# Two additions per tile of x on VectorE in place of GpSimd, and new queue orders

**Profile.** The page is one execution under the profiler, slowest core; times in us unless marked ns, Lnnn a source line. Parts: engine busy times, 40 slices in busy tenths (PEclk is TensorE's granted clock), DMA queues, the critical chain, the costliest instruction groups (busy, mean ns, idle before and its releaser), DMA issues.

```text
span 1572.4 us, 32126 instructions; the slowest of 8 cores (1556.7 to 1572.8 us)
## 1 busy us (share of the span) xinstructions
PE 1477.6 (94%) x9699; PEld 966.8 (61%) x9856; DVE 1115.3 (71%) x1839; ACT 857.9 (55%) x1423; POOL 752.4 (48%) x488
## 2 busy tenths in 40 slices
PE   3795999999999999999999999999999999999983
PEld 2563666666666666666666666666666666666631
DVE  4985767776777776677677667767766776766875
ACT  3544555455665555565555556565555655555555
POOL 2445454455545454554545455454545444454650
PEclk9998999999999999999999999999999999999997
DMA  6675323223232313322231333223132322323212
GB/s 188 187 159 72 94 67 95 55 81 95 88 87 69 95 49 87 95 88 82 74 94 45 92 90 93 79 77 87 49 95 89 94 70 86 80 56 95 68 54 67
DMA packets 137353, 136.30 MB, mean 87 GB/s; under 512 B 82400, under 2 KB 115168, under 8 KB 137184
## 3 DMA queue, kind: packets, MB, share of 16 engines
q1 hardware_dynamic: 135104, 134.24, 30.9%
q10 hardware_dynamic: 2080, 0.01, 0.1%
HBM read 81.80 MB, written 33.56 MB: 73 GB/s over the span
## 4 chain that ended last, share of the span: by engine, by line
PE 88%; DMA 3%; DVE 3%; issue 3%; ACT 2%; SPq 1%; DVEq 0%; POOL 0%; ACTq 0%; POOLq 0%
PE G L517 35%; PE PX L557 20%; PE M L576 13%; PE PY L557 10%; PE PZ L557 5%; PE G L495 3%; PE G L503 2%; DMA qw<-qT 1%; DMA Z<-wbT 1%; DMA R<-wbT 1%; DVE U L809 0%; ACT junk L1233 0%; DMA qT<-q 0%; DVE Z L759 0%; DVE wbl L843 0%
## 5 line engine op out<-in xcount | busy, mean ns | idle before, releaser
L576 PE MATMUL M<-qw,qT 128*128 128x512 bf16 x937 | 230.2, 383 | 37.7 <-DMA qT<-q 33.1
L1172 ACT ACTIVATE h<-G,omlbb,oml 128x256 f32<-128x256 f32 x251 | 136.7, 559 | 202.4 <-PE G L517 196.3
L342 POOL TENSOR_TENSOR Z<-R,bcr 128x1024 f32<-128x1024 f32 x64 | 153.1, 2392 | 191.7 <-DMA R<-x 188.2
L517 PE MATMUL G<-xl,wbh 128*128 128x256 bf16 x1736 | 225.0, 273 | 0.0
L517 PE MATMUL G<-xh,wbl 128*128 128x256 bf16 x1736 | 225.0, 273 | 0.0
L517 PE MATMUL G<-xh,wbh 128*128 128x256 bf16 x1736 | 225.0, 273 | 0.0
L355 POOL TENSOR_TENSOR hlA<-h,hhA 128x512 bf16<-128x512 f32 x96 | 118.4, 1234 | 204.4 <-ACT hhA L1182 204.4
L517 PEld LDWEIGHTS G<-xh,wbh 128*128 128x128 bf16 x1736 | 169.9, 98 | 64.9
L700 DVE TENSOR_TENSOR_SCAN h<-lam,carry,h 128x256 f32<-128x256 f32 x248 | 199.5, 819 | 1.7 <-issue 1.1
L800 DVE SCALAR_TENSOR_TENSOR U<-M,stat,csr 128x512 f32<-128x512 f32 x128 | 92.9, 743 | 137.0 <-PE M L576 137.0
L576 PEld LDWEIGHTS M<-qw,qT 128*128 128x128 bf16 x1024 | 100.8, 99 | 143.9 <-issue 38.0
(11 more groups left out here) (154 smaller groups left out, 2512.8 us busy)
## 6 DMA issues: line engine op xcount, KB each, us to landing
R<-x SPq DMA_DIRECT2D x64, 512.0 KB, 4.2
y<-U SPq DMA_DIRECT2D x64, 512.0 KB, 3.2
xst<-xT SPq DMA_DIRECT2D x31, 1024.0 KB, 6.6
U<-rhsT SPq DMA_DIRECT2D x6, 512.0 KB, 6.3
Z<-wbT SPq DMA_DIRECT2D x8, 256.0 KB, 10.3
qw<-wcT SPq DMA_DIRECT2D x4, 512.0 KB, 11.0
R<-wbT SPq DMA_DIRECT2D x6, 256.0 KB, 6.2
xst<-xT SPq DMA_DIRECT2D x8, 128.0 KB, 7.4
```

The lines of the kernel that those rows point to most:

```text
L342: e.tensor_tensor(Z[n % 4][:], R[n % 3][:], bcr[:], OP.add).then_inc(S["g_xc"], 1)
L517: ins = e.matmul(bk[:, 0:CT], w[:, k * D + j * 128:k * D + (j + 1) * 128], x[:, k * CT:(k + 1) * CT], start=(i == 0), stop=(i == 23))
L576: ins = e.matmul(M[half][:, 0:512], qT[n % 2][:, k * 128:(k + 1) * 128], qw[:, k * D + half * 512:k * D + (half + 1) * 512], start=(k == 0 ...
L1172: e.activation(h[:, j * CT:(j + 1) * CT], bk[:, 0:CT], AF.Identity, bias=omlbb[:, j:j + 1], scale=oml[:, j:j + 1]).then_inc(S["a_v"], 1)
```

**Timings so far.**

| | before |
|---|---|
| median of 3 runs, us | 1574.9 (1573.2 to 1634.7) |
| profiled execution, us | 1574.95 |
| its span, slowest core, us | 1572.8 (all cores: 1556.7 to 1572.8) |
| TensorE matmul busy | 1477.6 us, 94% |
| VectorE busy | 1115.3 us, 71% |
| ScalarE busy | 857.9 us, 55% |
| GpSimd busy | 752.4 us, 48% |

**Task.**

```python
# x: (8, 8192, 1024) fp32
lam    = sigmoid(log_lambda_raw)
values = (1 - lam) * (x @ Wb.T + bb)
h[t]   = lam * h[t-1] + values[t]            # recurrence over 8192 steps
z      = h @ Wc.T + bc + x
x1     = layernorm(x + layernorm(z) * gamma + beta)
# int8 product: rows of x1 and columns of rhs are rounded by absmax scales
q, s   = round(x1 / s), absmax(x1) / 127
x2     = (q @ round(rhs / t)) * s * t
out    = layernorm(x1 + x2)
```

**Modification.**

`x_bc` and `x_beta`, unchanged in what they compute, are issued by VectorE. Their semaphores are renamed from g_xc, g_xb to v_xc, v_xb. The subtraction for the low part of weight block B11 moves to VectorE too. The orders on all queues (loads, GpSimd, TensorE, VectorE, ScalarE) are new throughout; of these the diff keeps the steady loops and VectorE's head around `scales` and its tail.

```diff
-ON_GPSIMD = ('B11', 'B21')
+ON_GPSIMD = ('B21',)
...
         def prog_gpsimd(e):
-            def x_bc(n):
...
-                e.tensor_tensor(Z[n % 4][:], R[n % 3][:], bcr[:], OP.add).then_inc(S["g_xc"], 1)
-
-            def x_beta(n):
...
-                e.tensor_tensor(R[n % 3][:], R[n % 3][:], bet[:], OP.add).then_inc(S["g_xb"], 1)
...
             for k in range(2, NP - 2):
-                x_bc(2 * k)
                 low(k, "S2")
                 low(k, "S1")
                 sum4(k)
-                x_beta(2 * k)
-                x_bc(2 * k + 1)
-                x_beta(2 * k + 1)
+                low(k, "A22")
+                low(k, "S4")
+                low(k + 1, "A11")
                 sum3(k + 1)
-                low(k + 1, "A11")
-                low(k, "S4")
+                low(k + 1, "S3")
                 sum1(k + 1)
                 low(k + 1, "A12")
-                low(k + 1, "S3")
                 sum2(k + 1)
-                low(k + 1, "A22")
...
         def prog_tensor(e):
...
                 third(2 * k, 0)
+                product(k + 1, 4)
                 group(k + 2, 6)
-                product(k + 1, 4)
+                product(k + 1, 5)
+                group(k + 2, 7)
                 third(2 * k, 1)
-                group(k + 2, 7)
-                product(k + 1, 5)
+                product(k + 1, 6)
+                begin(k + 3)
                 third(2 * k + 1, 0)
-                begin(k + 3)
+                begun(k + 3)
                 third(2 * k + 1, 1)
-                begun(k + 3)
-                product(k + 1, 6)
                 group(k + 3, 1)
...
         def prog_vector(e):
+            def x_bc(n):
+
+                e.wait_ge(S[f"d_r{n % 3}"], 16 * (n // 3 + 1))
+                if n == 0:
+                    e.wait_ge(S["d_bc"], 16)
+                if n >= 4:
+                    e.wait_ge(S["v_r2"], n - 3)
+                elif n >= 2:
+                    e.wait_ge(S["wh_T3"], n - 1)
+                    e.wait_ge(S["wl_T3"], n - 1)
+                    e.wait_ge(S["v_rq"], n + 1)
+                e.tensor_tensor(Z[n % 4][:], R[n % 3][:], bcr[:], OP.add).then_inc(S["v_xc"], 1)
+
+            def x_beta(n):
+                e.wait_ge(S["v_xc"], n + 1)
+                if n == 0:
+                    e.wait_ge(S["d_beta"], 16)
+                e.tensor_tensor(R[n % 3][:], R[n % 3][:], bet[:], OP.add).then_inc(S["v_xb"], 1)
```

More of the change, by code:

```diff
@@ L263, in prog_sync @@
             load_xt(1)
-            load_rhs(0)
+            load_row(bet, 1, "d_beta")
+            load_rhs(1)
             load_row(bcr, 2, "d_bc")
-            load_rhs(1)
+            load_rhs(2)
             load_x(0)
-            load_rhs(2)
-            load_row(bet, 1, "d_beta")
             load_rhs(3)
+            load_rhs(4)
             load_x(1)
-            load_rhs(4)
             load_xt(2)
+            load_row(gam, 0, "d_gamma")
+            load_rhs(5)
             turn_rhs(0)
-            load_row(gam, 0, "d_gamma")
+            load_x(2)
             turn_rhs(1)
-            load_rhs(5)
-            load_x(2)
             turn_rhs(2)
+            load_rhs(6)
             turn_rhs(3)
-            load_rhs(6)
             load_rhs(7)
             turn_rhs(4)
-            load_xt(3)
             turn_rhs(5)
             turn_rhs(6)
+            scales_out()
             load_x(3)
-            load_x(4)
-            scales_out()
+            load_xt(3)
+            scales_in()
             turn_rhs(7)
             turn_q(0)
-            scales_in()
             turn_q(1)
+            load_xt(4)
+            load_x(4)
             store_y(0)
[L295 to L303, removed]
-                store_y(2 * k + 1)
+            for k in range(0, NP - 5):
+                store_y(2 * k + 1)
+                load_x(2 * k + 5)
+                turn_q(2 * k + 2)
+                load_x(2 * k + 6)
+                turn_q(2 * k + 3)
+                store_y(2 * k + 2)
+                load_xt(k + 5)
+            store_y(2 * NP - 9)
+            load_x(2 * NP - 5)
             turn_q(2 * NP - 8)
-            load_x(2 * NP - 5)
             load_x(2 * NP - 4)
@@ L405, in prog_gpsimd @@
             wc_low("B21", 0)
-            wc_low("B11", 0)
-            wc_low("B11", 1)
             wc_low("B21", 1)
+            low(0, "A11")
             sum3(0)
-            low(0, "A11")
             low(0, "S3")
             sum1(0)
+            sum2(0)
             low(0, "A12")
-            sum2(0)
-            x_bc(0)
             low(0, "S2")
             low(0, "S1")
+            sum4(0)
             low(0, "A22")
-            sum4(0)
-            x_bc(1)
-            x_beta(0)
             low(0, "S4")
-            low(1, "A11")
             sum3(1)
-            x_bc(2)
             low(1, "S3")
@@ L428, in prog_gpsimd @@
             sum2(1)
+            low(1, "A11")
+            low(1, "S1")
             low(1, "A12")
-            low(1, "S1")
             low(1, "S2")
-            x_beta(1)
+            low(1, "A22")
             sum4(1)
             low(1, "S4")
-            low(1, "A22")
-            x_bc(3)
-            x_beta(2)
             sum3(2)
@@ L601, in prog_tensor @@
             group(1, 2)
+            group(1, 3)
+            group(1, 4)
             product(0, 1)
-            group(1, 3)
+            group(1, 5)
             product(0, 2)
-            group(1, 4)
+            group(1, 6)
             product(0, 3)
-            group(1, 5)
+            group(1, 7)
             product(0, 4)
-            group(1, 6)
+            begin(2)
             product(0, 5)
[L611 to L614, removed]
             begun(2)
             group(2, 1)
+            product(0, 6)
             group(2, 2)
+            product(1, 0)
             group(2, 3)
@@ L901, in prog_vector @@
             low_wb(0, 0)
+            low_x0(0)
+            wc_low("B11", 0)
+            low_x0(1)
             low_wb(1, 0)
+            wc_low("B22", 0)
+            low_x0(2)
+            one_less()
+            low_x0(3)
             low_wb(2, 0)
             low_wb(3, 0)
-            low_x0(0)
-            wc_low("B22", 0)
             low_wb(4, 0)
[L908 to L911, removed]
             low_wb(5, 0)
+            wc_sum("T1", 0)
             low_x0(4)
+            low_x0(5)
             low_wb(6, 0)
-            low_x0(5)
+            wc_sum("T3", 0)
+            low_wb(7, 0)
             low_x0(6)
-            wc_sum("T1", 0)
-            wc_sum("T3", 0)
+            low_wb(0, 1)
             wc_low("T1", 0)
-            low_wb(7, 0)
             low_x0(7)
+            wc_low("B11", 1)
             wc_sum("T2", 0)
+            scan(0, 0)
             wc_sum("T4", 0)
-            low_wb(0, 1)
-            wc_low("T3", 0)
[L926 to L931, removed]
+            low_wb(1, 1)
+            low_wb(2, 1)
+            wc_sum("T1", 1)
+            wc_sum("T3", 1)
+            scan(0, 1)
+            wc_low("T3", 0)
+            scan(0, 2)
             low_wb(3, 1)
-            scan(0, 1)
+            low_wb(4, 1)
+            scan(0, 3)
             wc_low("T1", 1)
+            low_wb(5, 1)
             wc_sum("T2", 1)
[L936 to L941, removed]
             low_wb(6, 1)
-            wc_low("T3", 1)
+            rhs_max(0)
             low_wb(7, 1)
@@ L947, in prog_vector @@
             scan(0, 5)
+            rhs_round(0)
             low_x(1, 0)
+            keep(0, 0)
             low_x(1, 1)
             scan(0, 6)
+            scan(0, 7)
+            wc_low("T2", 0)
+            rhs_max(1)
+            rhs_max(2)
+            wc_low("T4", 0)
+            scan(1, 0)
             wc_sum("T4", 1)
[L952 to L955, removed]
+            wc_low("T3", 1)
+            x_bc(0)
+            wc_low("T2", 1)
@@ L956, in prog_vector @@
+            scan(1, 1)
             keep(0, 1)
             evict(0, 0)
-            rhs_round(0)
-            scan(1, 0)
+            rhs_max(3)
             evict(0, 1)
-            scan(1, 1)
-            rhs_max(2)
             scan(1, 2)
+            wc_low("T4", 1)
             rhs_round(1)
-            wc_low("T4", 1)
+            rhs_max(4)
+            x_bc(1)
+            evict(0, 2)
             scan(1, 3)
+            rhs_round(2)
+            scan(1, 4)
             keep(1, 0)
-            evict(0, 2)
@@ L969, in prog_vector @@
-            rhs_max(3)
             evict(0, 3)
-            rhs_max(4)
-            evict(0, 4)
[L973 to L977, removed]
+            low_x(2, 0)
+            rhs_round(3)
+            scan(1, 5)
+            low_x(2, 1)
+            scan(1, 6)
+            rhs_round(4)
+            scan(1, 7)
+            evict(0, 4)
             rhs_max(5)
-            rhs_round(4)
+            x_beta(0)
             evict(0, 5)
+            mean1(0)
@@ L981, in prog_vector @@
+            rhs_max(6)
             evict(0, 6)
-            low_x(2, 0)
             rhs_round(5)
-            low_x(2, 1)
```

(314 more changed lines are left out.)

150 lines of the change are left out of this document (61 added, 89 removed).

**After the run.** The kernel now needs 2.1% more time.

| | before | after |
|---|---|---|
| median, us | 1575.6 | 1608.7 |
| ratio, 95% interval | | 1.0212 (1.0189 to 1.0236) |
| span of the slowest core, us | 1572.8 | 1605.2 |
| span of the fastest core, us | 1556.7 | 1600.8 |
| TensorE busy, us | 1477.6 (94%) | 1490.3 (93%) |

The change costs 33 us, 2.1%, far outside the noise; whether it is more than 2% stays open, since the interval holds that value. Some executions of every kernel here have the cores of one die at a lower clock and take longer (1634.7 us in one of four before, 1778.3 in one of four after); the medians of three or more executions count them, while ratios, intervals and profiles don't. First the page's slices of the kernel after; TensorE's clock is nearly as before.

What follows compares the result with a forecast made beforehand. TensorE was taken to bound the kernel where the change acts. The terms summed as 1574.9 + 0 (steady loop) + 0 (head) + 3 (tail) = 1578 us, 8 times in 10 between 1567 and 1596.

Steps and rivals of the forecast that it cites:

- The step that failed: Steady loop: TensorE has no wait to shorten, about 18% of VectorE stays free; 0 us if evictions come in time.
- The way named to the other side: Steady loop: an eviction waits behind an addition, TensorE stops 1.22 us in some 28 pairs, 34 us; over 2% slower 0.10.
- The additions' price: On VectorE: 128 additions of two fp32 tiles at 1.22 us each add 156 us.
- The head: Before the scales: about 8.5 us more VectorE work, offset by steps the new order puts behind them; 0 us, give or take 4.
- The tail: Between the last evictions: an x_bc and two x_beta in VectorE's queue, up to 3 x 1.22 = 3.7 us, 3 taken.
- The bound on a gain: At both ends: a gain above 2% needs 31 us, more than the two idle spells together give; chance 0.03.

**Why the prediction was wrong.**

The prediction forecast 1578 us (1567 to 1596), no change. Measured were 1608.7 us, 1.0212 (1.0189 to 1.0236) times the 1575.6 of before. **The main cause is the new order of VectorE's steady loop together with GpSimd's work in the same microseconds.** Two VectorE steps (`low_x`) make the low part of the next chunk of x, and the new order puts another step between them (`resid3`, an addition behind the third product), all three behind the chunk's last scan. In each pair of tiles TensorE's matmuls on that low part (`begun`) wait 1.2 us for the second low_x, 35.3 us in 30 waits where it was 0.8. With the two low_x put back side by side, ahead of resid3, the kernel took 1583.4 us; with VectorE's order kept and GpSimd's `sum1`, which the same scan releases, held until both low_x were made, 1570.2 us. Moving only the additions, in the old orders, took 1579.4 us.

- **The step that failed: the steady loop costs "0 us, if evictions still come in time behind the longer queue", since TensorE has no wait there and about 18% of VectorE stays free.** The free share was real (VectorE was 76% busy from 220 to 800 us, even less than the 82% forecast), and it was beside the point. What decides is the time from the end of a chunk's last group to the second low_x: TensorE has 7.8 us of other work there, VectorE's chain took 8.4 us in one period and about 9 in most. The new order in the diff and the old durations of about 1.2 us a step would have given about 6.5 us and so no wait; that is what the chain took when GpSimd was held back. What tipped it was the slowing: resid3 at 2.2 to 2.3 us and low_x at 1946 ns in the mean. The prediction put no price on VectorE and GpSimd steps that run side by side, though the kernel before showed one: its rounding step took 2.78 us beside a GpSimd addition and 0.69 us away from it.
- **The way named to the other side** (one addition's time lost in each pair, because an eviction waits in VectorE's queue, 1612 us) came within 4 us of the time, but a slowdown of over 2% got a chance of 0.10 only, and the way named the wrong pair: evictions behind an addition, where it was low_x behind resid3. That it came out at nearly the same time per pair, 1.22 us against 1.2, is luck. No addition stands in that chain; leaving out beta's 64 additions left the time at 1607.7 us.
- **The additions' price**, 1.22 us each and 156 us in all, held: 78.2 + 79.7 = 157.9 us. But VectorE's busy time rose by only 84 us (1115.3 to 1199.6), as other steps got faster once GpSimd's additions were gone: the rounding step alone went from 1621 to 703 ns, 59 us, and the copies of the scan's last column from 708 to 217 ns, 31 us, while low_x gave back 46 us by falling beside GpSimd's sums.
- **The head, 0 us give or take 4**, held in its size on the slowest core, and not in its reason. The first third product starts at 155.6 us, before at 156.5. The scales of the quantised weights were expected at about the same time; they came at 113.9 us instead of 132.5. The 18.6 us went into the DMA legs behind them: the chain of waits of the kernel after, start and duration, reads

```profile
117.31 10.17 DMA csrow<-csc
...
127.96 24.10 DMA qw<-qT
```

  since the order puts the last turn of the weights behind the scales' way out and in (10.2 us), and it then took 24.1 us where it had taken 17.8. Why it took longer was not tried. On the four cores that had been the fastest, TensorE's wait for the first turned tile of q grew from 9.4 to 9.9 us before to 18.8 to 21.8 after.
- **The tail, +3 us** for additions between the last evictions, does not show: TensorE's waits that the profile names there fell from 21.7 to 17.6 us.
- **The bound on a gain** was read too low. The prediction said that TensorE's idle time at the two ends is less than 31 us; 15.4 and 8.5 us are, but the last 32 us of the kernel before hold 22 us more. Nothing hung on it.

The Trainium skill bears on the slowing, page "SBUF — State Buffer". By its section "Who interferes with whom", a VectorE instruction with two SBUF inputs contends with a GpSimd instruction that reads SBUF; by its section "SBUF: two separate sides", whichever starts first has the shared ports for the whole instruction. The trace agrees with the first: low_x took 1946 ns in the mean beside GpSimd's sums and 1219 ns when `sum1` was held back, GpSimd's low(A) parts 1911 ns against 1234 before, and the third product's eviction, which reads PSUM, kept its time (741 ns, 743 before). The rows of one period fit the second, with low_x at 1.22 us while the `sum1` beside it took 2.34 and the resid3 behind it 2.29; no run tests it alone.

**What to carry to other kernels.**

Where one engine is busy all the time, judge a new order of another engine's queue by the deadlines inside the loop (what the busy engine does between the event and its need, against the sum of the steps queued in between, at the durations they have beside other engines' work) and not by the share of time that stays free: here a 76% busy VectorE lost 1.2 us per pair, and an 80% busy one (466 of 580 us) lost none. When work is moved between VectorE and GpSimd, look at which steps will then run at the same time (here the steps with two inputs from SBUF, and the rounding step), above all where one engine's step releases the other's: the last scan released GpSimd's sums just as VectorE began a chain with a deadline. Holding back the engine with time to spare can be a cheap cure: 1608.7 to 1570.2 us for one wait.

**What the hardware showed that was not expected.**

- Where a row of VectorE steps ran beside a row of GpSimd steps, both came out about equally long: 1.2 to 1.3 us steps of either became 1.9 to 2.3 us on both (resid3 2.29, GpSimd's sums 2.34 and 2.25). A VectorE step could also keep its 1.22 us while the GpSimd step beside it took 2.34 (a low_x) or 2.12 (an x_beta, with `sum1` held back). The mean of a group hides this, since only the steps that overlap are hit: low_x ranged from 1201 to 2115 ns.
- Taking 128 additions of 2.4 to 2.5 us (316 us) off GpSimd lowered its busy time by 220 us only, and adding 158 us to VectorE raised its by 84 us. GpSimd's low(A) parts alone took 65 us more than before (118.5 to 183.5).
- In the profiled execution of the kernel after, the spans of the cores lie within 4.4 us (6 and 8 us in two others), in that of the kernel before within 16.1 us. Part of it is that first wait in the head: before, it was 9.4 to 9.9 us on the four faster cores and 14.8 to 17.9 on the others, after 18.8 to 23.3 on all. The rest is open.
